# Heads in three table batches instead of two, and the joined fourth-block matmul from head 3 on

**Profile.** One profiled execution on the slowest core, in us unless ns is written; L12 is line 12 of the kernel. 1 busy time (PEld: TensorE's weight loads), 2 busy tenths in 40 slices (PEclk: granted clock), 3 DMA queues, 4 the chain that ended last, 5 costly groups with the idle time before them and its releaser, 6 DMA issues.

```text
span 196.8 us, 4605 instructions
## 1 busy us (share of the span) xinstructions
PE 183.9 (93%) x1336; PEld 174.1 (88%) x1336; DVE 140.9 (72%) x417; ACT 98.4 (50%) x293; POOL 94.0 (48%) x97
## 2 busy tenths in 40 slices
PE   0499899899999999999999999999999999999992
PEld 0368789799999999999999999999999999999981
DVE  4999997877566766667777666676666666667753
ACT  2779467455436544444445555445545544444330
POOL 5549474955244544555555555444444444555000
PEclk9999999999999999999999999999999999999999
DMA  3810484484288767675666566666666665643332
GB/s 112 308 82 14 151 263 114 127 258 153 68 270 281 242 193 218 179 219 170 219 189 199 187 213 205 194 190 202 213 213 213 207 208 184 217 145 107 108 110 107
DMA packets 21093, 35.68 MB, mean 181 GB/s; under 512 B 3498, under 2 KB 4554, under 8 KB 20956
## 3 DMA queue, kind: packets, MB, share of 16 engines
q1 hardware_dynamic: 21084, 35.57, 57.9%
HBM read 27.09 MB, written 8.47 MB: 181 GB/s over the span
## 4 chain that ended last, share of the span: by engine, by line
PE 76%; DVE 17%; ACT 2%; issue 2%; DMA 1%; DVEq 0%
PE ffn_ps L931 45%; PE conv_ps L917 23%; PE ffn_ps L950 4%; DVE w_lo L730 2%; PE zt_ps L941 2%; PE pick_ps L912 2%; DVE conv_ps L802 1%; DVE ang_c L594 1%; DMA modes<-modes_in 1%; DVE o_sb L762 1%; DVE ex_q L564 1%; ACT L498 1%; DVE sin_f L691 1%; DVE sin_f L688 1%; ACT c_hi L523 1%
## 5 line engine op out<-in xcount | busy, mean ns | idle before, releaser
L931 PE MATMUL ffn_ps<-w_hi,c_hi 128*128 128x256 f32 (+1 forms) x256 | 78.4, 306 | 0.7 <-DVE o_sb L762 0.7
L387 POOL TENSOR_TENSOR u_split<-u_raw,u_split 128x512 fp32r<-128x512 f32 x31 | 41.0, 1322 | 75.2 <-ACT u_split L440 75.2
L931 PE MATMUL ffn_ps<-w_hi,c_lo 128*128 128x256 f32 (+1 forms) x256 | 74.0, 289 | 0.0
L931 PE MATMUL ffn_ps<-w_lo,c_hi 128*128 128x256 f32 (+1 forms) x256 | 73.8, 288 | 0.0
L931 PEld LDWEIGHTS ffn_ps<-w_hi,c_hi 128*128 128x128 f32 x256 | 48.1, 188 | 1.2 <-issue 1.0
L931 PEld LDWEIGHTS ffn_ps<-w_lo,c_hi 128*128 128x128 f32 x256 | 48.4, 189 | 0.0
L931 PEld LDWEIGHTS ffn_ps<-w_hi,c_lo 128*128 128x128 f32 x256 | 48.2, 188 | 0.0
L823 DVE TENSOR_TENSOR c_lo<-conv_ps,c_hi 128x512 fp32r<-128x512 f32 x32 | 22.1, 691 | 29.4 <-ACT c_hi L523 29.4
L391 POOL TENSOR_TENSOR t_lo<-t_raw,t_hi 128x512 fp32r<-128x512 f32 x30 | 40.0, 1335 | 0.6 <-ACT t_hi L444 0.6
L917 PE MATMUL conv_ps<-u_split,t_hi 128*128 128x512 f32 (+2 forms) x196 | 38.9, 335 | 0.0
L917 PEld LDWEIGHTS conv_ps<-u_split,t_hi 128*128 128x128 f32 x196 | 31.8, 189 | 2.8
(11 more groups left out here) (140 smaller groups left out, 205.9 us busy)
## 6 DMA issues: line engine op xcount, KB each, us to landing
u_raw<-u_in SPq DMA_DIRECT2D x32, 256.0 KB, 3.4
x_sb<-x_in SPq DMA_DIRECT2D x32, 256.0 KB, 3.0
t_raw<-kpad SPq DMA_DIRECT2D x31, 256.0 KB, 3.7
out<-o_sb SPq DMA_DIRECT2D x31, 256.0 KB, 2.1
w_raw<-wt_in SPq DMA_DIRECT2D x1, 1024.0 KB, 5.5
lb<-lb_in SPq DMA_DIRECT2D x1, 256.0 KB
la<-la_in SPq DMA_DIRECT2D x1, 256.0 KB
out<-o_sb SPq DMA_DIRECT2D x2, 128.0 KB, 1.8
```

Of the source, the lines that this page charges most:

```text
L387: P_.tensor_tensor(u_lo[:, p], u_raw[:, p], u_hi[:, p].bitcast(f32), ALU.subtract).then_inc(u_lo_ready, 1)
L931: mm = nc.tensor.matmul(ffn_ps[:, p, bank, 0:cols.stop - cols.start], cc[:, p, j * P:(j + 1) * P], w[:, j, cols], start=(n == 0 and j == 0 ...
```

**Old kernel.**

| | before |
|---|---|
| median of 3 runs | 198.57 us (198.42 to 198.62) |
| profiled execution, its own time | 198.56 us |
| span of its trace | 196.8 us |
| PE busy | 183.9 us (93%) |
| DVE busy | 140.9 us (72%) |
| ACT busy | 98.4 us (50%) |
| POOL busy | 94.0 us (48%) |
| granted TensorE clock | 1.00 |
| chain that ended last | PE 76%, DVE 17%, ACT 2%, issue 2%, DMA 1% |

**Task.**

```python
dtA = A * dt[:, None]
P = dtA[:, :, None] * jnp.arange(length, dtype=jnp.float32)
Cs = Cc * (jnp.exp(dtA) - 1.0) / A
K = 2.0 * jnp.einsum('hn,hnl->hl', Cs, jnp.exp(P)).real
...
y = jnp.fft.irfft(u_f * k_f, n=n)[..., :Lq]      # causal convolution of u*mask with K
y = y + u_m * D[:, None]
return y * mask[:, None, :]
...
y = jnp.einsum('bth,oh->bto', x, W_base) + b_base
z = jnp.einsum('bth,erh->bter', x, A)
contribs = jnp.einsum('bter,eor->bteo', z, Bm) * SCALING
alpha = jax.nn.softmax(jnp.log(prior + EPS) + logits / GAMMA, axis=-1)
return y + jnp.einsum('bteo,bte->bto', contribs, alpha)
```

**Change tried.** Three batches of heads, 0 to 7, 8 to 19 and 20 to 31, take the place of two. The pieces of the second batch's tables are half as long, and those of the third are put into steps 3 to 10; the k products of heads 8 to 31 are split in two lots, after step 4 and after step 9, and go to zt_ps instead of pick_ps. Steps 0 to 11 are written out instead of 0 to 5. In the prologue the tables of heads 0 to 3 are finished before those of heads 4 to 7, the Toeplitz tile of head 0 comes in one transfer instead of two, its low part is made before the fine table of the second batch, and some of the idle matmuls (warm_up) are moved. FAR0 goes from 6 to 3.

```diff
@@ -17,16 +17,15 @@
...
 G = H // GH
-BATCHES = ((0, 8), (8, H))
-MIDDLE = 19
+BATCHES = ((0, 8), (8, 20), (20, H))
 ET, E, R = 16, 4, 8
...
 LORA_K = 3 * E * R + 2
-WARM_UP, FILL, EARLY = 8, 2, 10
-FAR0 = 6
+WARM_UP, EARLY = 3, 8
+FAR0 = 3
 KROW = P + L
@@ -172,7 +171,7 @@
...
         far_ps = pick_ps[:, 0:2 * P].rearrange("p (a n) -> p a n", a=2)
-        late_k_ps = pick_ps[:, 0:(G - 2) * FINE].rearrange("p (g b) -> p g b", b=FINE)
+        late_k_ps = zt_ps[:, P:P + (G - 2) * FINE].rearrange("p (g b) -> p g b", b=FINE)
         pick_a_ps = ffn_ps[:, 0, 0, 0:J * (E * R + E)].rearrange("p (j n) -> p j n", j=J)
@@ -185,10 +184,9 @@
...
         k_done, k_ready = sem("k_done"), sem("k_ready")
-        k_stored = [sem(f"k_stored{n}") for n in range(3)]
+        k_stored = [sem(f"k_stored{n}") for n in range(4)]
         coarse_ready, late_coarse_ready = sem("coarse_ready"), sem("late_coarse_ready")
-        first_block_loaded, first_block_hi, first_block_lo = (
-            sem("first_block_loaded"), sem("first_block_hi"), sem("first_block_lo"))
+        first_block_hi, first_block_lo = sem("first_block_hi"), sem("first_block_lo")
         pick_ready, picked, pick_used = sem("pick_ready"), sem("picked"), sem("pick_used")
@@ -216,7 +214,7 @@
-        LOOP = (3, 15)
+        LOOP = (6, 15)
@@ -262,24 +260,21 @@
-            row = kpad[0:1, :]
             for g in range(2):
-            def store_late_k():
-                sp.wait_ge(k_ready, 3)
+            def store_late_k(n):
+                first, last = BATCHES[n]
+                sp.wait_ge(k_ready, n + 2)
                 for h in range(GH):
-                    rows = kpad[2 * GH + h::GH, P:].rearrange("g (a b) -> a g b", b=FINE)
-                    sp.dma_start(rows, k_sb[h * COARSE:(h + 1) * COARSE, 2:, :]).then_inc(k_stored[2], 16)
+                    rows = kpad[first + h:last:GH, P:].rearrange("g (a b) -> a g b", b=FINE)
+                    sp.dma_start(rows, k_sb[h * COARSE:(h + 1) * COARSE, first // GH:last // GH, :]).then_inc(k_stored[n + 1], 16)
...
             sp.wait_ge(k_stored[0], 16)
-            sp.dma_start(t_raw[:, 0, 0:P], bass.AP(row.tensor, row.offset + 1, [[1, P], [1, P]])).then_inc(
-                first_block_loaded, 16)
-            sp.dma_start(t_raw[:, 0, P:], bass.AP(row.tensor, row.offset + 1 + P, [[1, P], [1, L - P]])).then_inc(
-                t_loaded[0], 16)
+            load_t(0, 0)
             load_t(1, 1)
@@ -289,14 +284,18 @@
...
                         sp.wait_ge(k_stored[1], 16)
+                    if not inner and s == 6:
+                        sp.wait_ge(k_stored[2], 16 * GH)
                     if inner:
-                        sp.wait_ge(k_stored[2], 16 * GH)
+                        sp.wait_ge(k_stored[3], 16 * GH)
                     load_t(s + 2, p)
...
                 if not inner and s == 5:
-                    store_late_k()
+                    store_late_k(1)
+                if not inner and s == 10:
+                    store_late_k(2)
                 if here(s - 3, inner):
@@ -396,8 +395,8 @@
...
                         pool.wait_ge(pool_step, done)
-                    if first and w == 16:
-                        pool.wait_ge(first_block_lo, 1)
+                    if first == BATCHES[1][0] and w == 16:
+                        pool.wait_ge(t_lo_ready, 1)
                     by = amp[:, sides, first:last, w:w + 1].broadcast_to([P, sides.stop - sides.start, last - first, top - w - 1])
@@ -411,14 +410,20 @@
...
             done = decays(*BATCHES[1], done, (4, 8, 16))
-            pool.wait_ge(t_lo_ready, 1)
-            coarse_turns(slice(MIDDLE, H), done).then_inc(late_coarse_ready, 1)
-            done += 1
             pool.wait_ge(t_lo_ready, 2)
+
+            pool_done = [done]
...
                 split_t(h, p)
+                if not inner and h == 4:
+                    coarse_turns(slice(*BATCHES[2]), pool_done[0]).then_inc(late_coarse_ready, 1)
+                    pool_done[0] += 1
+                if not inner and h == 5:
+                    pool_done[0] = decays(*BATCHES[2], pool_done[0], (1, 2, 4))
+                if not inner and h == 6:
+                    pool_done[0] = decays(*BATCHES[2], pool_done[0], (8, 16))
@@ -470,15 +475,16 @@
...
             A.activation(lora_b[LORA_K - 2:LORA_K, :], b_raw[LORA_K - 2:LORA_K, :], ACT.Copy).then_inc(lora_b_hi, 1)
-            coarse_angles(BATCHES[1][0], MIDDLE - 4)
+            coarse_angles(8, 14)
             act.wait_ge(picked, 3)
             A.activation(w_hi[:, :, L:], pick_a_ps, ACT.Copy).then_inc(w_hi_ready, 1)
-            coarse_angles(MIDDLE - 4, MIDDLE)
-            act.wait_ge(first_block_loaded, 16)
+            coarse_angles(14, 16)
+            act.wait_ge(t_loaded[0], 16)
             A.activation(t_hi[:, 0, 0:P], t_raw[:, 0, 0:P], ACT.Copy).then_inc(first_block_hi, 1)
-            act.wait_ge(t_loaded[0], 16)
             A.activation(t_hi[:, 0, P:], t_raw[:, 0, P:], ACT.Copy).then_inc(t_hi_ready, 1)
+            coarse_angles(16, 18)
             split_t(1, 1, 16)
+            coarse_angles(18, 20)
@@ -492,6 +498,9 @@
...
                     split(h)
+                if not inner and s == 1:
+                    fine_sines(1)
+                    coarse_sines(1)
                 h = s - 2
@@ -507,6 +516,9 @@
...
                     split(s + 1)
+                if not inner and s == 7:
+                    fine_sines(2)
+                    coarse_sines(2)
@@ -521,10 +533,6 @@
...
                     nc.scalar.activation(c_hi[:, p], conv_ps[:, p], ACT.Copy).then_inc(c_hi_ready, 1)
-                if not inner and s == 0:
-                    fine_sines(1)
-                if not inner and s == 1:
-                    coarse_sines(1)
@@ -696,30 +704,40 @@
-            late = slice(*BATCHES[1])
-
-            def late_k_out():
-                dve.wait_ge(k_done, 3)
-                V.tensor_tensor(k_sb[:, 2:], late_k_ps, d_lag0[:, 2:], ALU.add).then_inc(k_ready, 1)
+            late, third = slice(*BATCHES[1]), slice(*BATCHES[2])
+
+            def late_k_out(n):
+                groups = slice(BATCHES[n][0] // GH, BATCHES[n][1] // GH)
+                dve.wait_ge(k_done, n + 2)
+                V.tensor_tensor(k_sb[:, groups], late_k_ps[:, groups.start - 2:groups.stop - 2], d_lag0[:, groups],
+                                ALU.add).then_inc(k_ready, 1)
...
             dve.wait_ge(sin_ready, 1)
-            t_f = did(fine_rotate(hs))
+            front, back = slice(0, GH), slice(GH, 2 * GH)
+            dve.wait_ge(d_loaded, 16)
+            dve.wait_ge(len_loaded, 16)
+            t_f = did(fine_rotate(front))
             dve.wait_ge(sin_ready, 2)
             dve.wait_ge(amp_c_ready, 1)
-            coarse_side(hs).then_inc(table_ready, 1)
+            coarse_side(front).then_inc(table_ready, 1)
             after(t_f)
-            t_f = did(fine_join(hs))
+            t_f = did(fine_join(front))
             after(t_f)
-            fine_side(hs).then_inc(table_ready, 1)
-            dve.wait_ge(len_loaded, 16)
+            fine_side(front).then_inc(table_ready, 1)
+            t_f = did(fine_rotate(back))
+            coarse_side(back).then_inc(table_ready, 1)
+            after(t_f)
+            t_f = did(fine_join(back))
+            dve.wait_ge(k_done, 1)
+            V.tensor_tensor(k_sb[:, 0], first_k_ps[0], d_lag0[:, 0], ALU.add).then_inc(k_ready, 1)
+            after(t_f)
+            fine_side(back).then_inc(table_ready, 1)
             V.tensor_tensor(mask[:, :, :], len_i[:, :].rearrange("p (o b) -> p o b", o=1).broadcast_to([P, J, B]),
...
                             ALU.is_gt).then_inc(mask_ready, 1)
-            dve.wait_ge(d_loaded, 16)
-            for g in range(2):
-                dve.wait_ge(k_done, g + 1)
-                V.tensor_tensor(k_sb[:, g], first_k_ps[g], d_lag0[:, g], ALU.add).then_inc(k_ready, 1)
+            dve.wait_ge(k_done, 2)
+            V.tensor_tensor(k_sb[:, 1], first_k_ps[1], d_lag0[:, 1], ALU.add).then_inc(k_ready, 1)
             dve.wait_ge(u_hi_ready, 1)
@@ -732,15 +750,13 @@
...
             V.tensor_tensor(t_lo[:, 0, 0:P], t_raw[:, 0, 0:P], t_hi[:, 0, 0:P].bitcast(f32), ALU.subtract).then_inc(first_block_lo, 1)
+            dve.wait_ge(t_hi_ready, 1)
+            V.tensor_tensor(t_lo[:, 0, P:], t_raw[:, 0, P:], t_hi[:, 0, P:].bitcast(f32), ALU.subtract).then_inc(t_lo_ready, 1)
             t_f = did(fine_turns(late))
...
             after(t_f)
-            t_f = did(fine_whole(late))
-            dve.wait_ge(t_hi_ready, 1)
-            V.tensor_tensor(t_lo[:, 0, P:], t_raw[:, 0, P:], t_hi[:, 0, P:].bitcast(f32), ALU.subtract).then_inc(t_lo_ready, 1)
-            after(t_f)
-            fine_rest(late).then_inc(ang_ready, 1)
+            table_step = [did(fine_whole(late))]
@@ -804,9 +820,6 @@
...
                         V.tensor_tensor(t_lo[:, 1], t_raw[:, 1], t_hi[:, 1].bitcast(f32), ALU.subtract).then_inc(t_lo_ready, 1)
```

(61 more changed lines are left out.)

**Estimate beforehand.** VectorE sets the pace until about 38 us, then back-to-back matmuls on TensorE. 198.57 - 1.45 - 0.6 - 0.3 + 1.1 + 0.2 = 197.5 us; predicted 197.4 us, range 196.3 to 198.5.

**After the run.** Run time went up by 1.5%.

The changed kernel took 201.72 us (median of 4 runs, 201.43 to 206.01) and the kernel before, on the same chip, 198.59 us. The ratio is 1.0148, with a 95% interval of 1.0118 to 1.0178: 1.5% slower, about 2.9 us. The other three runs lie between 201.43 and 201.95 us.

A forecast was written before the change was run, and what follows sets the result against it.

The forecast's parts named there:

- That the third batch's pieces on VectorE cost TensorE nothing: Third batch, steps 3 to 10: the sum charged ScalarE's table loads and k-product waits, with no term for VectorE's table pieces.
- That half the heads make half the piece: VectorE's table pieces ahead of head 0's low Toeplitz part: the change halves them; the longest had taken 0.88 us.
- The early gain of 1.45 us: Head 0: its conv_ps and the first feed-forward matmul after it come about 1.45 us earlier.
- That two later waits of 0.6 us in all go: TensorE's waits of 0.33 us for t_lo of head 3 and 0.27 us for o_sb of head 0 should go.
- 0.3 us from three more joined matmuls: Heads 3 to 5: two of twelve matmuls go, one comes in, about 0.1 us a head, 0.3 us gained.
- 1.1 us for two table loads on ScalarE: Step 7 on: third-batch sines between exponentials load ScalarE's table twice more, 1.28 us each; TensorE stalls 1.1 us in all.
- 0.2 us for the transposes that wait for VectorE to take the k products into k_sb: Transposes of heads 3 and 8 wait while VectorE takes the k products out of zt_ps: 0.2 us lost.
- The way to the other side: VectorE falls behind with far and third-batch tables, with table loads stalling TensorE over 3 us: 199.3 us; slower had chance 0.11.

**Why the prediction was wrong.**

The forecast was 197.4 us, faster (its terms add up to 197.5 us); the kernel took 201.7 us, 1.5% slower than before, and above the upper end of the range, 198.5 us. The main cause of the measured outcome is that short VectorE operations on the new tables, from SBUF to SBUF, stand where GpSimd is running a product from SBUF: each then lasts until that product has ended. With three of them moved, in the same kernel, to a place where GpSimd is idle, they took 0.36 us each and not 1.46, and the time fell from 201.7 to 199.1 us. With one operation of 32 values a partition put into each of the three old places it was back at 201.4 us. Two more stand in such a place early on, ahead of the mask product of head 1; with only the second of these put behind it, the time of the changed kernel fell by 1.5 us. Together these 4.1 us are nearly all of the 4.2 us between the forecast's sum and the measured time.

- **That the third batch's pieces on VectorE cost TensorE nothing.** This is the step that failed. The sum charged the third batch with 1.1 us for ScalarE's table loads and 0.2 us for two transposes, and had no term for its table pieces on VectorE. Three of them cost 2.6 us.
- **That half the heads make half the piece.** The forecast said that the change halves the pieces. The coarse piece of twelve heads took 1.46 us beside GpSimd, where that of twenty-four had taken 0.55 us in the kernel before, at a moment when GpSimd was idle. Beside GpSimd such a piece ended 0.04 us (32 values) to 0.22 us (384 values) after GpSimd's product, so that its length was set by the product and hardly by its size. More and smaller pieces are then more chances to wait. One piece did go from 0.88 to 0.47 us with half the values, but that was luck: both stood beside a GpSimd operation, which had gone from 1.02 to 0.52 us, and with GpSimd idle the smaller one took 0.25 us. The 0.88 us that the forecast read as the cost of the work was itself such a wait in part. The timeline of VectorE of the kernel before shows more of it: two operations of 384 values with both inputs in SBUF took 1.04 us beside GpSimd's products and 0.54 us beside none, and the coarse piece of 24 heads its 0.55 us.

```profile
26.43 0.55 DVE L591 TENSOR_SCALAR sin_c<-ang_c 128x768 f32<-128x768 f32 x1
...
36.13 1.04 DVE L691 TENSOR_TENSOR sin_f<-sin_f 128x384 f32<-128x384 f32 x1
...
40.13 0.54 DVE L694 TENSOR_TENSOR amp<-amp,sin_f 128x384 f32<-128x384 f32 x1
```

- **The early gain of 1.45 us.** The direction was right and the size too large: the first feed-forward matmul started 0.90 us earlier (25.75 against 26.65 us). It was gone again at the transpose of head 0 (33.61 against 33.29 us), since two coarse pieces, 1.46 and 1.53 us beside GpSimd, now both stood ahead of the mask product of head 1; before, only the first did. With the second behind it again, where it took 1.05 us and mostly filled VectorE's wait for ScalarE, the kernel took 200.18 us, 1.5 us less.
- **That two later waits of 0.6 us in all go.** Neither is listed any more, but nothing came of it: the first feed-forward matmul of head 2 started at 37.93 us, where it had started at 37.92 us. The lead was used up by then, and other waits had come or were to come: 0.64 us for the z_rows of head 0, 0.79 us for k_sb, 0.60 us for o_sb.
- **0.3 us from three more joined matmuls.** Not borne out. With the joined matmul from head 6 on again three runs took 201.1 to 201.7 us, against 201.4 to 202.0 us with it from head 3 on. The row of matmuls did get shorter (1.65 us for head 4, where it was 1.85 us); that this brings nothing while VectorE sets the pace is likely and not shown.
- **1.1 us for two table loads on ScalarE.** Right in size: with the sines of the third batch made copies, and so without the two loads of 1.28 us, the kernel took 200.66 us, 1.1 us less. The page ScalarE: Activation LUTs of the Trainium skill, section "What ACT_TABLE_LOAD costs", gives about 1283 ns for a load, and the trace agrees (1.28 us). It adds a drain of about 1380 ns to each switch; the trace shows none here, the first load started 0.03 us after z_rows ended and the sine 0.01 us after the load, and the measurement decides.
- **0.2 us for the transposes that wait for VectorE to take the k products into k_sb.** Too small: the wait was 0.79 us at head 3. But it was no cost of its own. With the three pieces moved it was gone from the list of PE's waits, as k_sb came in time.
- **The way to the other side**, at 199.3 us, was VectorE falling behind with the work of far (the adding up of the joined matmul) and the new tables, and stalling TensorE together with the table loads. VectorE did fall behind, but not from the amount of its work: with the same work and three pieces elsewhere the kernel took 199.1 us, and without the work of far in heads 3 to 5 it won 0.1 to 0.3 us.

With the three pieces and the early one moved the kernel took 0.4% less than the kernel before (ratio 0.9956, 0.9925 to 0.9987). So the idea of three batches was not what failed, but where their pieces stood.

**What to carry to other kernels.**

Before short work is put into a gap of VectorE, look at what GpSimd does at that moment: if it runs a product from SBUF and the new piece reads and writes only SBUF, count the piece as ending no earlier than that product, and not by its size. Best is a place where VectorE waits for ScalarE and GpSimd is idle; here it stood one operation further up, and moving three pieces there won 2.6 us. An operation of one engine that took 0.36 us in one place and 1.46 us in another, in one trace, is the sign to look for. Before the time of a piece is scaled with its size, look whether it was measured beside such a product.

**What the runs showed of the hardware.**

An operation on 128 x 32 values took 1.28 us on VectorE beside a GpSimd product that had started 0.05 us earlier, and ended 0.04 us after it; I had expected that two engines at the same memory slow each other in part. The cost goes the other way too, and is smaller there: GpSimd's next product took 1.40 us and not 1.29 where VectorE's piece had got in ahead of it (at 47.85 us in the kernel after, with VectorE in the last 0.27 us of its piece), and the product at 25.54 us took 1.68 us, where a VectorE operation of 0.55 us with both inputs in SBUF had started 0.02 us before it.
